# In the first stage, `values` moves up to stand directly behind the scores of the next step

## The chip, the cores and the metric

One NeuronCore of one Trainium2 chip runs the whole program. The metric is the time of one execution on the device in microseconds. TensorE multiplies and transposes, VectorE and ScalarE empty its banks and do the elementwise work, GpSimd does small powers and scalings, SyncE starts the transfers.

## The reference, cut to what matters

Four blocks stand one behind another: a Perceiver cross attention, a routed attention, a linear attention and a routed expert layer. The change is in the first one, for 8 batches of 256 context rows and 256 latents of width 256, with 8 heads of 64:

```python
x = layer_norm(x, ln_x_w, ln_x_b)
latents = layer_norm(latents, ln_l_w, ln_l_b)
q = latents @ Wq
kv = concatenate([x, latents], axis=1) @ Wkv
k, v = split(kv, 2, axis=-1)
...
q = l2norm(q) * q_scale
k = l2norm(k) * k_scale
sim = einsum('bhid,bhjd->bhij', q, k) * 8.0
sim = where(full_mask, sim, max_neg)
attn = softmax(sim, axis=-1)
out = einsum('bhij,bhjd->bhid', attn, v)
return layer_norm(out @ Wo, ln_o_w, ln_o_b)
```

## The kernel before

Each engine has a program of its own, written out by hand in the order in which it is to run. An engine takes its instructions in that order and waits at semaphores that other engines count up (`need(engine, semaphore, value)`), so the order in `step` is the order on the engine.

The first stage runs 64 steps, `g` = 0 to 63: 8 batches `b` of 8 steps `m`. A step handles one pair of heads (`p`, four in a batch) and one half of the 256 queries (`qt`). Its work is a pipeline. TensorE multiplies queries by keys for the pair, one step ahead (`scores_of(g + 1)`, L1886, 64 rows by 128 columns for each head). VectorE adds the mask and takes the maximum (L1545), ScalarE the exponential (L1713), VectorE the reciprocal (L1552), GpSimd scales (L1414). TensorE then turns the probabilities (`transposes_p`, L1894), VectorE copies those of one head out of bank 4 and ScalarE those of the other out of bank 5 (L1557, L1719). In each second step, `values(j)` (L1912) multiplies the turned probabilities of both halves of a head pair by v: 16 matmuls in tiles of 128 rows by 64 columns, all into bank 6, whose result ScalarE copies (L1726).

Between these stands the preparation of the next batch, `n` = `b` + 1, spread over the steps: `project_kq` and `project_v` (L1825, four matmuls each), squares of k and q on ScalarE (L1685), sums of heads on VectorE (L1529), a power on GpSimd (L1409), the norm on VectorE (L1534), `transposes_kq` (L1873) and their copies on ScalarE (L1692, L1695). The batch before is finished in the same steps: `out_project` (L1921) in step 1, first half into bank 7, second half into bank 6; VectorE takes the statistics of both and reads them out (L1562 to L1566, in `out_stats`; the second half is the first thing in its step 2); its normed tokens are turned into bank 6 at the end of step 5 (`transposes_h`, L1819), and ScalarE copies them out (L1703).

Bank 6 is thus used by `values`, by the second half of `out_project` and by the turned tokens. What `values` waits for says so:

```python
need(pe, a_pT[0], NT * j + NT)
need(pe, a_pT[1], NT * j + NT)
need(pe, a_oT, j)
if p == 0:
    need(pe, a_v, KT * b + KT)
    need(pe, a_y, NT * b)
if p == 2:
    need(pe, n_hT, b)
```

`a_y` is counted up by L1566, once for each half of a batch, `n_hT` by L1703, once for a batch. The pair `p` = 0 has its turn in step 2, `p` = 1 in step 4, `p` = 2 in step 6, `p` = 3 in step 0 of the next batch. In batch 7 there is no next batch to prepare, and its steps 2 and 6 hold no projections.

Of the kernel before, what the change touches and what calls it, by code (L numbers as in the profile page):

```python
# [16 lines left out]
NT = S // P  # L17
# [44 lines left out]
def need(eng, sem, value):  # L62

    if isinstance(value, int) and value <= 0:
        return
    eng.wait_ge(sem, value)


def build(nc, io):
# [5 lines left out]
    with ExitStack() as ctx:  # L75
# [1723 lines left out]
        def _(pe):  # L1799
            def transposes_x(b):  # L1800
                need(pe, a_xn, b + 1)
                for dt in range(ND):
                    if b:

                        if dt == 0:
                            need(pe, a_kqT, ITEMS * b)
                        else:
                            need(pe, a_v, KT * (b - 1) + 3)
                    for t in range(KT):
                        last = pe_.transpose(banks[xT_bank(b, dt)][:, P * t:P * t + P], xn_a[:, t, P * dt:P * dt + P],  # L1810
                                             ident[:, :])
                    last.then_inc(a_xT_ps, 1)

            def transposes_h(g, bank, src=None):
                src = h_cur[:, :, :] if src is None else src
                need(pe, n_h, g + 1)
                for dt in range(ND):
                    for t in range(NT):
                        last = pe_.transpose(banks[bank][:, S * dt + P * t:S * dt + P * t + P],  # L1819
                                             src[:, t, P * dt:P * dt + P], ident[:, :])  # L1820
                last.then_inc(n_ps, 1)
# [7 lines left out]
            def project_kq(b, i):  # L1829
                if i == 0:  # L1830
                    need(pe, a_xT, ND * b + ND)
                if b:
                    if i == 0:
                        need(pe, a_v, KT * b)
                    else:
                        need(pe, a_kn, ITEMS * b + i - 1)
                bank = kq_bank(b, i)
                if i < KT:
                    project(bank, i, wkv_a[:, :, 0:INNER], a_kq_ps)
                else:  # L1840
                    project(bank, i - KT + NT, wq_a, a_kq_ps)

            def project_v(b, t):

                if t == 0:
                    if b:
                        need(pe, a_kqT, ITEMS * b + 4)
                    else:
                        need(pe, a_kn, 1)
                if t == 1:  # L1850
                    if b:
                        need(pe, a_kn, ITEMS * b + 5)
                    else:
                        need(pe, a_v, 1)
                if t == 2:
                    need(pe, a_kn, ITEMS * b + 6)
                if t == 3:
                    need(pe, a_v, KT * b + 2)
                project(v_bank(b, t), t, wkv_a[:, :, INNER:], a_v_ps)

            def transposes_kq(b, i):
                need(pe, a_kn, ITEMS * b + i + 1)
                if b:
                    if i == 0:
                        need(pe, a_y, NT * (b - 2) + 1)
                    else:
                        need(pe, a_kqT, ITEMS * b + i)
                    if i == 4:
                        need(pe, a_v, KT * b + 1)
                else:  # L1870
                    need(pe, a_kqT, i - 1)
                for p in range(PAIRS_A):
                    last = pe_.transpose(banks[kqT_bank(b, i)][:, P * p:P * p + P], normed[:, i % 2, P * p:P * p + P],  # L1873
                                         ident[:, :])
                last.then_inc(a_kqT_ps, 1)

            def scores_of(g):

                b, m = divmod(g, STEPS)
                p, qt = divmod(m, NT)  # L1880
                if m == 0:
                    need(pe, a_kqT, ITEMS * b + ITEMS)
                need(pe, a_max, 2 * g)
                for jj in range(2):
                    rows = slice(DH * jj, DH * jj + DH)
                    last = pe_.matmul(banks[2 + jj][:, :], qT_a[rows, b % 2, p, P * qt:P * qt + P],  # L1886
                                      kT_a[rows, b % 2, p, :], start=True, stop=True)
                last.then_inc(a_s_ps, 1)

            def transposes_p(g, jj):  # L1890
                need(pe, a_sc, 2 * g + jj + 1)
                need(pe, a_pT[jj], g)
                for kt in range(KT):
                    last = pe_.transpose(banks[4 + jj][:, P * kt:P * kt + P],  # L1894
                                         prob_ring[g % 2][:, jj, P * kt:P * kt + P], ident[:, :])
                last.then_inc(a_pT_ps, 1)

            def values(j):

                b, p = divmod(j, PAIRS_A)  # L1900
# [8 lines that stand above are left out]
                for kt in range(KT):  # L1909
                    for jj in range(2):  # L1910
                        at = DH * (2 * p + jj)
                        last = pe_.matmul(banks[6][DH * jj:DH * jj + DH, 0:S], v_a[:, b % 2, kt, at:at + DH],  # L1912
                                          probsT[:, jj, S * kt:S * kt + S], start=kt == 0, stop=kt == KT - 1)
                last.then_inc(a_pv, 1)

            def out_project(b, qt):
                need(pe, a_oT, PAIRS_A * b + PAIRS_A)
                if b == 0 and qt == 0:
                    pe.wait_ge(w2_in, 16)
                for p in range(PAIRS_A):  # L1920
                    last = pe_.matmul(banks[7 - qt][:, 0:D], oT_a[:, p, P * qt:P * qt + P], wo_a[:, p, :],  # L1921
                                      start=p == 0, stop=p == PAIRS_A - 1)
                last.then_inc(a_wo_ps, 1)

            def step(g):
                b, m = divmod(g, STEPS)
                n = b + 1
                if m != STEPS - 1:
                    scores_of(g + 1)
                if b and m == 1:  # L1930
                    out_project(b - 1, 0)
                if n < B:
                    if m == 2:
                        project_kq(n, 1)
                        transposes_kq(n, 0)
                    if m == 3:
                        project_kq(n, 2)
                        transposes_kq(n, 1)
                    if m == 5:
                        transposes_kq(n, 3)  # L1940
                        project_kq(n, 5)
                    if m == 6:
                        project_v(n, 1)
                        transposes_kq(n, 4)
                    if m == 7:
                        project_v(n, 2)
                        scores_of(g + 1)
                if g and m % NT == 0:
                    values((g - 1) // NT)
                transposes_p(g, 0)  # L1950
                transposes_p(g, 1)
                if b and m == 1:
                    out_project(b - 1, 1)
                if n < B:
                    if m == 0:
                        project_kq(n, 0)
                    if m == 3:
                        project_kq(n, 3)
                    if m == 4:
                        project_kq(n, 4)  # L1960
                        transposes_kq(n, 2)
                    if m == 5:
                        project_v(n, 0)
                    if m == 6:
                        transposes_kq(n, 5)
                    if m == 7:
                        project_v(n, 3)
                if n + 1 < B and m == 7:
                    transposes_x(n + 1)
                if b and m == 5:  # L1970
                    need(pe, a_oT, PAIRS_A * b + 2)
                    transposes_h(b - 1, 6)
# [59 lines left out]
```

## Time and profile before

| | us |
|---|---|
| median of 3 executions | 757.01 |
| lowest and highest | 756.59, 761.40 |
| the profiled execution | 761.24 |
| its span, first to last instruction | 759.48 |
| its mean granted clock of TensorE | 0.948 of full |

The profile is that of one execution, the one of 761.24 us; times in the rows below count from the start of its span. In the timelines, instructions of one line that follow one another stand in one row with their count; the time in brackets is how long the engine was idle ahead of them, and who ended that.

### The profile page before, as it was taken

How to read it: one execution, taken by the hardware profiler on the slowest of the kernel's cores; microseconds unless marked ns; L12 is line 12 of the kernel's file. 1: busy time of each engine (PE TensorE's matmuls, PEld its weight loads, DVE VectorE, ACT ScalarE, POOL GpSimd, SP SyncE). 2: the span in 40 equal slices, each digit the busy share in tenths (PEclk: the TensorE clock that was granted, in tenths of full speed). 3: DMA queues.
4: the chain of work that ended last, by engine and by line, in shares of the span. 5: the costliest groups of instructions: out<-in, count | busy, mean ns of one | idle time of the engine just before them, and what ended most of it. 6: DMA issues, size and time to landing. Idle time of an engine off the chain costs nothing.

```text
span 759.5 us, 11406 instructions
## 1 busy us (share of the span) xinstructions
PE 682.8 (90%) x3536; PEld 430.4 (57%) x3536; DVE 485.6 (64%) x1322; ACT 364.7 (48%) x950; POOL 353.0 (46%) x608
## 2 busy tenths in 40 slices
PE   1989999999999999999998899999899997742888
PEld 0434555555555556555554667777565655631777
DVE  2445567576675666755758656666559998647923
ACT  1355555655566465555654355545467672100222
POOL 4535557366464674653735455664336563200000
PEclk9999999999999999999999999999999998555799
DMA  8920000000000000000000000003000000000003
GB/s 277 281 69 0 1 1 0 2 0 1 2 1 1 0 1 2 1 1 2 0 1 1 1 2 1 2 1 112 0 1 1 1 1 1 0 0 0 1 1 111
DMA packets 17802, 16.80 MB, mean 22 GB/s; under 512 B 4048, under 2 KB 16848, under 8 KB 17744
## 3 DMA queue, kind: packets, MB, share of 16 engines
q1 hardware_dynamic: 16736, 15.55, 6.3%
q8 instruction: 29, 0.48, 0.3%
q10 hardware_dynamic: 1008, 0.53, 0.2%
q14 instruction: 29, 0.24, 0.1%
HBM read 13.99 MB, written 2.10 MB: 21 GB/s over the span
## 4 chain that ended last, share of the span: by engine, by line
PE 77%; DVE 14%; POOL 3%; issue 3%; ACT 2%; DMA 1%; SPq 0%; POOLq 0%; DVEq 0%; ACTq 0%
PE bank L1825 18%; PE bank L1886 8%; PE bank L1912 8%; PE bank L1894 7%; PE bank L1921 4%; PE bank L971 4%; PE bank L1873 3%; PE bank L997 2%; PE bank L1267 2%; PE bank L1022 2%; PE bank L1302 2%; PE bank L1276 2%; PE bank L982 2%; PE bank L1008 2%; PE bank L1031 2%
## 5 line engine op out<-in xcount | busy, mean ns | idle before, releaser
L1825 PE MATMUL bank<-arena 128*128 128x512 f32 x256 | 125.8, 617 | 3.8 <-ACT arena L1679 2.6
L1409 POOL TENSOR_TENSOR rnorm<-sumsq,half 128x8 f32<-128x8 f32 x48 | 80.0, 1667 | 4.0
L1414 POOL TENSOR_SCALAR probs<-probs,recip_a 128x512 f32<-128x512 f32 x64 | 44.9, 709 | 68.2 <-DVE recip_a L1552 66.8
L1825 PEld LDWEIGHTS bank<-arena 128*128 128x128 f32 x256 | 44.8, 194 | 55.4 <-issue 48.1
L1886 PE MATMUL bank<-arena 64*128 64x512 f32 x256 | 72.3, 641 | 1.9 <-ACT arena L1695 1.0
L1414 POOL TENSOR_SCALAR scores<-scores,recip_a 128x512 f32<-128x512 f32 x64 | 44.1, 696 | 62.9 <-DVE recip_a L1552 60.8
L1713 ACT ACTIVATE probs<-probs,negmax 128x512 f32<-128x512 f32 x64 | 45.8, 721 | 54.6 <-DVE negmax L1545 54.6
L1713 ACT ACTIVATE scores<-scores,negmax 128x512 f32<-128x512 f32 x64 | 45.7, 714 | 54.3 <-DVE negmax L1545 54.3
L1912 PE MATMUL bank<-probsT,arena 128*64 128x256 f32 x512 | 63.8, 392 | 1.8 <-ACT hT_all L1703 1.1
L1545 DVE CUSTOM_DVE_ANT_0 scores<-bank,mask_row 128x512 f32<-128x512 f32 x64 | 41.5, 685 | 31.5 <-PE bank L1886 19.1
L1534 DVE TENSOR_TENSOR arena<-bank,rnorm 128x512 f32<-128x512 f32 x48 | 33.1, 690 | 37.2 <-POOL rnorm L1409 34.8
L1557 DVE COPY probsT<-bank 128x512 f32<-128x512 f32 x64 | 43.9, 685 | 20.1 <-PE bank L1894 19.0
L1719 ACT ACTIVATE probsT<-bank 128x512 f32<-128x512 f32 x64 | 37.9, 592 | 33.8 <-PE bank L1894 33.8
L1545 DVE CUSTOM_DVE_ANT_0 probs<-bank,mask_row 128x512 f32<-128x512 f32 x64 | 41.4, 684 | 19.9 <-PE bank L1886 19.8
L351 POOL TENSOR_SCALAR probs<-probs,recip_b 128x256 f32<-128x256 f32 x64 | 33.2, 531 | 42.8 <-DVE recip_b L527 42.8
L1912 PEld LDWEIGHTS bank<-probsT,arena 128*64 128x64 f32 x512 | 34.9, 139 | 31.9 <-issue 10.2
L1529 DVE TENSOR_REDUCE sumsq<-arena 128x8 f32<-128x512 f32 x48 | 32.6, 680 | 15.2 <-ACT arena L1685 15.2
L793 ACT ACTIVATE probs<-bank,negmax_b 128x256 f32<-128x256 f32 x64 | 29.5, 473 | 23.5 <-DVE negmax_b L522 23.5
L1685 ACT ACTIVATE arena<-bank 128x512 f32<-128x512 f32 x48 | 28.2, 588 | 23.2 <-PE bank L1825 22.8
L1873 PEld LDWEIGHTS bank<-ident,arena 128*128 128x128 f32 x192 | 23.0, 141 | 24.8 <-issue 14.6
L1894 PEld LDWEIGHTS bank<-ident,probs 128*128 128x128 f32 x256 | 28.8, 141 | 14.2 <-issue 9.0
L1894 PE MATMUL bank<-ident,probs 128*128 128x128 f32 x256 | 34.0, 275 | 1.6 <-DVE probsT L1557 1.4
(218 smaller groups left out, 1471.9 us busy)
## 6 DMA issues: line engine op xcount, KB each, us to landing
head_tab<-in_head_weights SPq DMA_DIRECT2D x1, 3072.0 KB
c_all<-in_ctx SPq DMA_DIRECT2D x4, 512.0 KB, 10.0
x_all<-in_x SPq DMA_DIRECT2D x4, 512.0 KB, 10.5
head_tab<-in_L_ffn_experts SPq DMA_DIRECT2D x1, 2048.0 KB, 8.6
out<-x_all SPq DMA_DIRECT2D x8, 256.0 KB, 2.1
arena<-in_L_xattn_Wkv SPq DMA_DIRECT2D x2, 512.0 KB, 9.6
h_all<-in_L_xattn_Wq SPq DMA_DIRECT2D x1, 512.0 KB, 9.9
h_all<-in_L_xattn_Wo SPq DMA_DIRECT2D x1, 512.0 KB, 13.8
```

The source lines that it names most:

```text
L351: last = pool_.tensor_scalar(probs[:, jj, S * t:S * t + S], probs[:, jj, S * t:S * t + S], recip_b[:, jj, t:t + 1], 1.0, ALU.mult, ALU.mult)
L1409: pool_.tensor_tensor(rnorm[:, i, :], sumsq[:, i, :], half[:, 0:HA], ALU.pow).then_inc(a_rn, 1)
L1414: pool_.tensor_scalar(tile, tile, recip_a[:, at:at + 1], 1.0, ALU.mult, ALU.mult).then_inc(a_sc, 1)
L1545: dve_.tensor_tensor_reduce(out=prob_ring[g % 2][:, jj, :], in0=banks[2 + jj][:, :], in1=mask_row[:, :], scale=-8.0, scalar=3e38, op0=ALU. ...
L1557: dve_.tensor_copy(queries_of(probsT[:, 0, :], g % NT), banks[4][:, :].rearrange("p (k n) -> p k n", n=P)) .then_inc(a_pT[0], 1)
L1713: act_.activation(tile, tile, ACT.Exp, bias=negmax[:, at:at + 1], scale=-1.0, accum_out=rowsum[:, at:at + 1]).then_inc(a_ex, 1)
L1719: act_.activation(queries_of(probsT[:, 1, :], g % NT), banks[5][:, :].rearrange("p (k n) -> p k n", n=P), ACT.Copy).then_inc(a_pT[1], 1)
L1825: last = pe_.matmul(banks[bank][:, :], xT_a[:, k, P * t:P * t + P], w[:, k, :], start=k == 0, stop=k == ND - 1)
L1873: last = pe_.transpose(banks[kqT_bank(b, i)][:, P * p:P * p + P], normed[:, i % 2, P * p:P * p + P], ident[:, :])
L1886: last = pe_.matmul(banks[2 + jj][:, :], qT_a[rows, b % 2, p, P * qt:P * qt + P], kT_a[rows, b % 2, p, :], start=True, stop=True)
L1894: last = pe_.transpose(banks[4 + jj][:, P * kt:P * kt + P], prob_ring[g % 2][:, jj, P * kt:P * kt + P], ident[:, :])
L1912: last = pe_.matmul(banks[6][DH * jj:DH * jj + DH, 0:S], v_a[:, b % 2, kt, at:at + DH], probsT[:, jj, S * kt:S * kt + S], start=kt == 0, s ...
```

## The change

In `step` of TensorE's program, the call of `values` goes from its place ahead of the transposes of the probabilities to one directly behind the scores of the next step. Everything that stood between is now behind it: in step 2 `project_kq(n, 1)` and `transposes_kq(n, 0)`, in step 6 `project_v(n, 1)` and `transposes_kq(n, 4)`. In steps 0 and 4, and in all steps of batch 7, nothing stood between.

```diff
@@ -1927,6 +1927,8 @@
                 n = b + 1
                 if m != STEPS - 1:
                     scores_of(g + 1)
+                if g and m % NT == 0:
+                    values((g - 1) // NT)
                 if b and m == 1:
                     out_project(b - 1, 0)
                 if n < B:
@@ -1945,8 +1947,6 @@
                     if m == 7:
                         project_v(n, 2)
                         scores_of(g + 1)
-                if g and m % NT == 0:
-                    values((g - 1) // NT)
                 transposes_p(g, 0)
                 transposes_p(g, 1)
                 if b and m == 1:
```

## Rows read from the trace of the kernel before

**Rows 1.** Busy time by stretch: from:to, length, each engine's busy us, then clock.

```profile
106.19:155.49 49.30, 49.30 (x253) 27.41 (x252) 32.65 (x96) 28.51 (x68) 28.25 (x41) 1.00 0.00 1
```

**Rows 2.** Timeline of TensorE, batch 1, steps 2 and 3: start, length, what.

```profile
106.19 1.13 PE L1886 MATMUL bank<-arena 64*128 64x512 f32 x4
107.25 1.98 PE L1825 MATMUL bank<-arena 128*128 128x512 f32 x4
109.07 0.60 PE L1873 MATMUL bank<-ident,arena 128*128 128x128 f32 x4
109.60 1.95 PE L1912 MATMUL bank<-probsT,arena 128*64 128x256 f32 x16
111.47 1.09 PE L1894 MATMUL bank<-ident,scores 128*128 128x128 f32 x8
...
115.38 0.60 PE L1873 MATMUL bank<-ident,arena 128*128 128x128 f32 x4
115.81 1.04 PE L1894 MATMUL bank<-ident,probs 128*128 128x128 f32 x8
```

**Rows 3.** Timeline of VectorE, batch 1.

```profile
105.91 0.69 DVE L1534 TENSOR_TENSOR arena<-bank,rnorm 128x512 f32<-128x512 f32 x1 [1.08 <-POOL rnorm L1409]
...
108.27 0.48 DVE L1566 SCALAR_TENSOR_TENSOR h_all<-bank,mv_o,h_all 128x256 f32<-128x256 f32 x1
...
114.23 0.69 DVE L1534 TENSOR_TENSOR arena<-bank,rnorm 128x512 f32<-128x512 f32 x1 [1.37 <-POOL rnorm L1409]
...
137.07 0.69 DVE L1557 COPY probsT<-bank 128x512 f32<-128x512 f32 x1 [2.35 <-PE bank L1894]
```

**Rows 4.** Timeline of VectorE, batch 7, step 2.

```profile
400.21 0.48 DVE L1566 SCALAR_TENSOR_TENSOR h_all<-bank,mv_o,h_all 128x256 f32<-128x256 f32 x1
```

**Rows 5.** Timeline of TensorE, batch 7, step 2.

```profile
399.60 1.13 PE L1886 MATMUL bank<-arena 64*128 64x512 f32 x4
400.84 1.95 PE L1912 MATMUL bank<-probsT,arena 128*64 128x256 f32 x16
```

**Rows 6.** Timeline of ScalarE, batch 1, steps 2 and 6.

```profile
110.82 0.57 ACT L1685 ACTIVATE arena<-bank 128x512 f32<-128x512 f32 x1
...
131.87 0.21 ACT L1703 ACTIVATION_READ_ACCUMULATOR hT_all<-bank 128x1 f32 x1
...
134.90 0.67 ACT L1695 ACTIVATE arena<-bank,qk_cols 128x512 f32<-128x512 f32 x1
```

**Rows 7.** Timeline of TensorE, batch 1, step 6 and the end of it.

```profile
131.09 1.13 PE L1886 MATMUL bank<-arena 64*128 64x512 f32 x4
...
133.97 0.60 PE L1873 MATMUL bank<-ident,arena 128*128 128x128 f32 x4
...
136.38 1.09 PE L1894 MATMUL bank<-ident,scores 128*128 128x128 f32 x8
137.31 0.60 PE L1873 MATMUL bank<-ident,arena 128*128 128x128 f32 x4
```

**Rows 8.** Timeline of TensorE, batch 0, steps 2 and 3.

```profile
54.31 1.98 PE L1825 MATMUL bank<-arena 128*128 128x512 f32 x4
58.58 0.80 PE L1873 MATMUL bank<-ident,arena 128*128 128x128 f32 x4 [2.29 <-DVE arena L1534]
59.31 3.44 PE L1912 MATMUL bank<-probsT,arena 128*64 128x256 f32 x16
...
66.58 0.60 PE L1873 MATMUL bank<-ident,arena 128*128 128x128 f32 x4
```

**Rows 9.** Busy time by stretch, columns as in rows 1; the clock is third from the end.

```profile
60.00:62.00 2.00, 2.00 (x13) 1.03 (x12) 1.01 (x3) 1.65 (x4) 0.72 (x2) 0.50 0.01 4
...
420.00:424.00 4.00, 2.58 (x19) 1.94 (x19) 2.53 (x7) 3.07 (x8) 2.95 (x5) 1.00 0.00 0
```

**Rows 10.** Timeline of VectorE, batch 0.

```profile
54.25 0.67 DVE L1557 COPY probsT<-bank 128x512 f32<-128x512 f32 x1
...
64.00 0.69 DVE L1534 TENSOR_TENSOR arena<-bank,rnorm 128x512 f32<-128x512 f32 x1
```

## The prediction

> **What bounds the kernel now.** I began with the busy shares on the first page of the profile, where TensorE stands far ahead of the other engines, and asked next where it has any slack, in the view that gives the busy time of each engine in set stretches. The change touches the first stage alone, and a batch of that stage, measured from the scores of one batch's third step to those of the next, takes 49.30 us, of which TensorE is busy for 49.30 us at full clock [rows 1]; five stretches in a row look so. VectorE is busy for 32.65 us of it, ScalarE for 28.51, GpSimd for 28.25. TensorE is the bound, and every wait that the change brings onto its queue lengthens the stage, unless it takes an idle time away elsewhere. Only the first batch has such an idle time. So the question is not what the moved matmuls cost (the same ones run) but whether their operands are there when they come earlier. For this I took the timelines: TensorE's for the order and the distance from one block's start to the next, then those of VectorE and ScalarE for what `values` waits for.
>
> **Where anything moves.** In steps 0 and 4 nothing stands between the scores and `values`, and in the last batch nothing does in steps 2 and 6, so the order stays there. It moves in step 2 and step 6 of batches 0 to 6: 14 places, in each of which `values` (16 matmuls) passes one projection (4 matmuls) and one set of four transposes. No DMA moves, and the programs of VectorE, ScalarE, GpSimd and SP stay as they are. What TensorE now holds back by its new place is that projection, those transposes, the transposes of the probabilities and the next scores.
>
> **The switch of tile shape.** From a block's start to the next one's, in step 2 of batch 1 [rows 2]: scores 1.06 us, projection 1.82, transposes of K 0.53, `values` 1.87 until the transposes of the probabilities start. One step later the same four transposes come directly before transposes of the probabilities and take 0.43, from 115.38 to 115.81 [rows 2]. So 0.10 us goes with the turn from 128\*128 transposes to the 128\*64 tiles of `values`, and the new order has transposes behind transposes: 0.10 less per place. Projection behind `values` doesn't occur in this stage; its cost lies between 0 and the 0.10 of the turn just read, against a projection behind scores. I take no difference, as it changes tile shape as the old order did; the other end would be 0.10 less, 1.4 us over 14 places. The Trainium skill's page "TensorEngine Tiling (Array Packing)", under "Key Properties", says that a change of tiling mode drains TensorE; by that rule the change saves one of three such drains at each place and would be a small gain (the third rival below has its time); the trace agrees with a price of 0.10 for a turn.
>
> **Step 2 of batches 1 to 6: a new wait.** `values` for the first head pair needs `a_y` at 2b: both output projections of the batch before must have been read from their banks by VectorE, because it writes one of these banks (6). Now it starts at 109.60; behind the scores it would be due at 107.25 [rows 2]. VectorE's second read of L1566 starts at 108.27 and takes 0.48: done at 108.75 [rows 3]. The old order had 0.85 us to spare there, the new one is 1.50 short. To this comes the way from VectorE to the first product. Batch 7 shows it, since its step 2 has `values` directly behind the scores already: that read ends at 400.21 + 0.48 = 400.69 [rows 4], `values` starts at 400.84, and 1.24 us behind the scores in place of 1.06 [rows 5]. So 0.15 us more, and `values` starts at 108.90: a stall of 1.65 us. VectorE comes so late because it waits 1.08 us for GpSimd's power ahead of a norm (L1534 at 105.91 [rows 3]), and then does that norm and the first half's statistics. None of this hangs on what the change moves. In batch 7 VectorE has no such norm to do, which is why it hardly shows there.
>
> Can the stall be given back inside the batch? TensorE had no idle time in it [rows 1], so there is none to give. Can it grow? The projection is now later, and behind it stands a chain: squares on ScalarE, sums on VectorE, power on GpSimd, norm on VectorE, then the next transposes of K. In the trace the projection starts at 107.25, the squares at 110.82 (after the exponentials) [rows 6], and the norm ends at 114.23 + 0.69 = 114.92 [rows 3]: 4.10 us from squares to norm. In the new order the exponentials are long done, so the squares start behind the projection, 1.82 us and some 0.10 after its start, and the norm ends 6.0 us after that start. The transposes come 8.13 us after the projection in the old order, 107.25 to 115.38 [rows 2], and 8.13 - 1.87 - 0.10 = 6.16 in the new. That is level: 0 to 0.1 us, taken as 0. So each batch pays 1.65 - 0.10 = 1.55, and six pay 9.3 us. With the price of the projection at its other end, and no hand-over at all, it would be 1.65 - 0.15 - 0.20 = 1.30, so 7.8.
>
> **Step 6 of batches 0 to 6: about level.** Here `values` for the third pair needs `n_hT` at b, as bank 6 held the transposed tokens, which ScalarE copies out. Scores start at 131.09, so `values` would be due at 132.15 [rows 7]; the copy ends at 131.87 + 0.21 = 132.08 [rows 6], and with 0.15 for the hand-over `values` starts at 132.23: 0.08 late. That is in batches 1 to 6; batch 0 has no such copy. Then 0.10 is saved on the turn. Behind it the transposes of the last K tile (137.31 [rows 7]) need a copy of 0.67 us (134.90 [rows 6]) of the tile before, which was turned at 133.97 with `values` in between, and now has only the transposes of the probabilities to hide in: 0.69 us from the first transpose until a copy can start (136.38 [rows 7] to 137.07 [rows 3]), 0.67 for it and some 0.1 of hand-over, against 0.43 + 0.93 us of cover (136.38 to 137.31 [rows 7]): 0.1 late. So +0.1 per batch in six and none in the first: +0.6, between -0.7 and +1.2.
>
> **Step 2 of batch 0: a gain.** Here TensorE projects at 54.31, then sits idle for 2.29 us until the norm lets the transposes start at 58.58; `values` starts at 59.31 and takes 3.44 us in place of 1.95 [rows 8], since the granted clock stood at 0.50 behind that idle time [rows 9]. Batch 0 has no output projection before it, so `values` waits only for the copied probabilities, done at 54.25 + 0.67 = 54.92 [rows 10]: it starts at about 55.0, the projection follows at 56.9, and the transposes at 58.7 hardly wait any more. That would bring the next step forward by 3.5 us. But the next transposes of K (66.58 [rows 8]) need the norm that ends at 64.00 + 0.69 [rows 10], and this norm hangs on the exponentials and sums of the other engines, not on TensorE. They start at 64.8 at the earliest: 1.8 us of gain, and 1.7 us of idle time moved one step on.
>
> **The sum.** 9.3 + 0.6 - 1.8 = +8.1 us. The profiled execution took 761.24 us (759.48 of span and 1.76 around it), so 769.3 for a like one. It lies 4.2 above the median of 757.01, which I put down to nothing that the change touches; the forecast is the median plus the sum, **765.1 us**, 1.07% slower.
>
> **Rivals.**
> *Clock falls at the new stalls.* A stall of 1.6 us per batch is new to a stage that ran at 1.00 throughout. For: the idle 2.29 us of batch 0 was followed by a stretch at 0.50, that is 1.2 in place of 2.4 GHz, in which 1.95 us of work took 3.44 [rows 8, 9]: 1.5 us per fall. Against: in the 4 us from 420.00 TensorE was busy for only 2.58, so idle for 1.42, and the clock stayed at 1.00 [rows 9]. Six falls would make it 765.1 + 9.0 = 774. The Trainium skill's page "TensorE: Matmul & The Clock Gate", in its part on the HAM clock gate, says that the throttle is the default, which activity lifts and idleness brings back; by that rule a stall can cost more than its own length, and the rows above show one idle time that did and one that didn't. Chance 0.12.
> *The first batch gives back all 3.5 us* if the norm that ends at 64.69 comes earlier by what TensorE gains. Against it speaks that this chain starts behind VectorE's first norm, for which the transposes at 58.58 wait already and which doesn't move. Then 757.0 + 9.3 + 0.6 - 3.5 = 763.4. Chance 0.10.
> *The wait doesn't bite, and the kernel is not slower.* The place is VectorE ahead of L1566. If it didn't lose the 1.08 us to the power on GpSimd, and put 0.57 of the 0.69 us of the norm behind the statistics, the read would be done at 107.1 and `values` would find its bank free [rows 3]. From there on only the saved turns (-1.4) and batch 0 (-1.8) count: 753.8. Against: that wait hangs on work of steps 0 and 1, ahead of everything that moves. Chance 0.06. That the change does nothing at all I exclude: TensorE's matmuls run in the order of the program in every row above.
>
> **How the numbers follow.** The forecast has 0.72. Its bounds: -1.5 (turn and hand-over in step 2), -1.3 or +0.6 (step 6), +1.5 if the typical execution has no clock fall in batch 0 to lose, +1.5 if its idle time of 1.7 us one step later brings the fall there; so +5.3 to +11.7, that is 762.3 to 768.7. The runs before spread from 756.59 to 761.40, which the median of a few can share, so 761 to 771 takes in 8 of 10; outside lie the full clock rival and the one in which nothing bites. About 1% (7.6 us, so 764.6) is what a measurement of this kernel tells from no change; the forecast stands just above it. Slower by over 1%: 0.42 of the 0.72 and the clock rival, 0.54. Within 1%: 0.30, the 0.10 of the first batch and 0.04 of the last rival, 0.44. Faster: the other 0.02 of it.
>
> **What would show it.** In the trace of the changed kernel: TensorE idle for 1.5 to 1.7 us ahead of `values` in step 2 of batches 1 to 6, released by L1566; idle under 0.15 ahead of `values` in step 6; a batch of 50.8 to 51.0 us in place of 49.3; four transposes of K taking 0.43; in batch 0 no long wait before the first transposes of K and one of about 1.7 before the second. I am wrong if the batch still takes 49.3 us, if the granted clock falls inside batches 1 to 6, or if the wait shows at another line.

## The result, and the profile after

The changed kernel took 771.00 us in the median of 4 executions (770.12 to 772.74), against 757.17 before (756.59 to 761.40): ratio 1.0158, 95% interval 1.0120 to 1.0195. It is slower, by 13.8 us where 8.1 were forecast. The profiled execution took 770.97 us, with a span of 769.2.

The view of waits says at once where the change bites. It sums up, for TensorE between 40 and 400 us, whom it waited for, how long in total, how often and at most:

```profile
PE bank L1912 <- DVE h_all L1566: 9.3, 6, 1.6
PE bank L1873 <- DVE arena L1534: 1.6, 1, 1.6
PE bank L1825 <- ACT arena L1692: 1.0, 6, 0.2
PE bank L1886 <- ACT arena L1695: 1.0, 1, 1.0
PE bank L1912 <- DVE probsT L1557: 0.6, 1, 0.6
```

The first line is the wait that was forecast, `values` for L1566, six times and 1.6 us at most. The third line was not forecast: six times, a projection waits for ScalarE's copy of a turned K tile (L1692). The second is the wait of batch 0, which moved one step on.

A batch, from the scores of its third step to those of the next batch, in the view of busy time by stretch, first batch 0, then batch 1 (that of [rows 1], 49.30 us before):

```profile
53.01:104.23 51.22, 48.97 (x249) 26.81 (x248) 29.79 (x86) 29.11 (x69) 30.50 (x45) 1.00 0.00 1
...
104.23:155.69 51.46, 49.67 (x253) 27.76 (x253) 32.47 (x96) 28.64 (x68) 28.18 (x41) 1.00 0.00 1
```

Batch 1 got 2.16 us longer. TensorE is now busy for 49.67 us of it, no longer for all of it, and the clock stays at 1.00. Batches 2 to 5 take 51.46 too, batch 6 takes 48.97 in place of 46.88, and batch 0 takes 51.22, where it took 52.94 before. From the first of these scores to the last ones of the stage that makes +11.1 us.

TensorE's timeline of batch 1, steps 2 and 3, then the ends of steps 5 and 6 (it answers to [rows 2, 7]):

```profile
104.23 1.13 PE L1886 MATMUL bank<-arena 64*128 64x512 f32 x4
106.92 1.95 PE L1912 MATMUL bank<-probsT,arena 128*64 128x256 f32 x16 [1.56 <-DVE h_all L1566]
108.80 1.98 PE L1825 MATMUL bank<-arena 128*128 128x512 f32 x4
110.62 0.60 PE L1873 MATMUL bank<-ident,arena 128*128 128x128 f32 x4
111.05 1.04 PE L1894 MATMUL bank<-ident,scores 128*128 128x128 f32 x8
112.02 1.13 PE L1886 MATMUL bank<-arena 64*128 64x512 f32 x4
113.08 1.98 PE L1825 MATMUL bank<-arena 128*128 128x512 f32 x4
114.99 0.66 PE L1873 MATMUL bank<-ident,arena 128*128 128x128 f32 x4
...
127.56 1.04 PE L1894 MATMUL bank<-ident,probs 128*128 128x128 f32 x8
128.77 1.98 PE L1825 MATMUL bank<-arena 128*128 128x512 f32 x4 [0.17 <-ACT arena L1692]
...
131.12 1.13 PE L1886 MATMUL bank<-arena 64*128 64x512 f32 x4
132.26 1.95 PE L1912 MATMUL bank<-probsT,arena 128*64 128x256 f32 x16
...
136.39 1.04 PE L1894 MATMUL bank<-ident,scores 128*128 128x128 f32 x8
137.47 0.63 PE L1873 MATMUL bank<-ident,arena 128*128 128x128 f32 x4
```

Read it start to start. `values` comes 2.69 us behind the scores. The four transposes take 0.43 (110.62 to 111.05) where they took 0.53. In step 3 the transposes come 1.91 us behind the projection at 113.08, not 1.82, as the norm that they need ends late (114.25 + 0.69 = 114.94 in the rows below). In step 5 the projection comes 1.21 us behind the transposes of the probabilities; before it was 0.87. At the end of step 6 the transposes of K come 1.08 us behind, in place of 0.93.

VectorE in the same batch, the read that `values` waits for, and then what stands behind the later projection (it answers to [rows 3]):

```profile
106.29 0.48 DVE L1566 SCALAR_TENSOR_TENSOR h_all<-bank,mv_o,h_all 128x256 f32<-128x256 f32 x1
...
114.25 0.69 DVE L1534 TENSOR_TENSOR arena<-bank,rnorm 128x512 f32<-128x512 f32 x1 [1.51 <-POOL rnorm L1409]
114.85 0.68 DVE L1545 CUSTOM_DVE_ANT_0 scores<-bank,mask_row 128x512 f32<-128x512 f32 x1
```

The read ends at 106.77 and `values` starts 0.15 later, the hand-over that batch 7 had shown. Further down, the maximum for step 4 (114.85) stands in VectorE's queue behind the norm of the tile that was projected late. The scores for it start at 112.02, so it comes 2.83 us behind them. Before it was this row, for scores at 112.50 [rows 2], 2.33 us:

```profile
114.83 0.68 DVE L1545 CUSTOM_DVE_ANT_0 scores<-bank,mask_row 128x512 f32<-128x512 f32 x1
```

So VectorE is half a microsecond later against TensorE. In the chain that ended last, that half microsecond runs on without a break from this maximum to ScalarE's copy in step 5, by way of VectorE's sums and norms, GpSimd's power (again at 122.65) and ScalarE's exponentials (126.71).

Batch 0, TensorE's timeline (it answers to [rows 8]):

```profile
54.74 1.95 PE L1912 MATMUL bank<-probsT,arena 128*64 128x256 f32 x16 [0.60 <-DVE probsT L1557]
56.62 1.98 PE L1825 MATMUL bank<-arena 128*128 128x512 f32 x4
58.44 0.60 PE L1873 MATMUL bank<-ident,arena 128*128 128x128 f32 x4
...
64.48 0.66 PE L1873 MATMUL bank<-ident,arena 128*128 128x128 f32 x4 [1.60 <-DVE arena L1534]
```

The idle 2.29 us is filled, `values` takes 1.95 us and not 3.44, and 1.60 us of idle time come back one step later.

The chain of work that ended last shows the change of regime in one line. Shares of the span, before and then after:

```profile
PE 77%; DVE 14%; POOL 3%; issue 3%; ACT 2%; DMA 1%; SPq 0%; POOLq 0%; DVEq 0%; ACTq 0%
```

```profile
PE 53%; DVE 23%; POOL 10%; issue 7%; ACT 6%; DMA 1%; DVEq 0%; SPq 0%; POOLq 0%; ACTq 0%
```

A quarter of the span has left TensorE's part of the chain. In batch 1 before, all of the chain was TensorE's. Now it runs through VectorE and GpSimd to L1566 and `values` in step 2, and from the projection of step 2 to that of step 5 through VectorE, GpSimd and ScalarE.

### The profile page after: what moved, and what is told of

It reads as the page before. It is cut to its first block, busy times and chain, and to the rows that moved or that the text cites. A ratio compares the mean times of both kernels' runs of the same rounds, so it can differ in the third digit from the quotient of the medians.

```text
span 769.2 us, 11406 instructions
## 1 busy us (share of the span) xinstructions
PE 682.5 (89%) x3536; PEld 431.3 (56%) x3536; DVE 484.4 (63%) x1322; ACT 364.9 (47%) x950; POOL 352.0 (46%) x608
## 4 chain that ended last, share of the span: by engine, by line
PE 53%; DVE 23%; POOL 10%; issue 7%; ACT 6%; DMA 1%; DVEq 0%; SPq 0%; POOLq 0%; ACTq 0%
PE bank L1825 11%; POOL rnorm L1409 5%; PE bank L1912 5%; PE bank L1886 4%; PE bank L971 4%; PE bank L1894 3%; PE bank L1267 2%; ACT scores L1713 2%; PE bank L997 2%; PE bank L1022 2%; PE bank L1302 2%; PE bank L1276 2%; PE bank L1008 2%; PE bank L1031 2%; PE bank L982 2%
## 5 line engine op out<-in xcount | busy, mean ns | idle before, releaser
L1912 PEld LDWEIGHTS bank<-probsT,arena 128*64 128x64 f32 x512 | 36.7, 136 | 47.7 <-issue 25.4
L1719 ACT ACTIVATE probsT<-bank 128x512 f32<-128x512 f32 x64 | 37.9, 592 | 13.8 <-PE bank L1894 12.9
L1407 POOL TENSOR_SCALAR sumsq<-sumsq 128x8 f32<-128x8 f32 x48 | 11.6, 242 | 55.2 <-DVE sumsq L1529 54.1
```

The lines of the kernel that those rows point to most:

```text
L1719: act_.activation(queries_of(probsT[:, 1, :], g % NT), banks[5][:, :].rearrange("p (k n) -> p k n", n=P), ACT.Copy).then_inc(a_pT[1], 1)
```

## The experiments

The theory after this profile: the loss has two parts. One is the wait for L1566 ahead of `values` in step 2. The other comes from the projection that now stands behind `values`, so that the chain behind it reaches VectorE's queue late; it shows as time lost in steps 3 and 5. Its rival: the losses in steps 3 and 5 are echoes of the stall itself, and go with it.

### Each place by itself

`values` moved in step 2 alone:

```diff
+                early = m == 2
+                if g and m % NT == 0 and early:
+                    values((g - 1) // NT)
...
-                if g and m % NT == 0:
+                if g and m % NT == 0 and not early:
```

> values is moved in step 2 alone (7 places); step 6 is as before. Theory: step 2 carries nearly all of the loss: 1.56 us idle ahead of values, minus 0.10 of the turn, then 0.09 in step 3 and 0.36 in step 5 behind the projection that came later; a batch of 51.2 to 51.3 us against 49.30 before and 51.46 with the whole change; about 1 us less in all than the whole change, 769 to 770 us. Rival: step 6 has a share of its own in the loss (its values wait for the copied tokens), then a batch is under 50.8 and the time under 767.

771.24 us, ratio 1.0150 (1.0110 to 1.0190), 51.29 us per batch. The waits of TensorE are the same five as with the whole change. Step 2 carries nearly all of the loss, 1.99 of the 2.16 us per batch; a share of step 6 that would leave a batch under 50.8 us is not there. The time is a microsecond over what was expected.

`values` moved in step 6 alone (`early = m == 6` in the same edit):

> values is moved in step 6 alone (7 places); step 2 is as before. Theory: 0.08 us idle ahead of values, 0.10 saved on the turn, 0.1 to 0.15 behind it at the next transposes of K: a batch of 49.3 to 49.5 us, 757 to 758.5 us in all. The wait of 0.17 us in step 5 stays away. Rival: step 6 carries a part of the 2.16 us per batch: then 49.8 us or more per batch, and 760 us.

759.87 us against 759.61 of before beside it, ratio 1.0009 (0.9988 to 1.0029), 49.45 us per batch: 0.15 more. The time lies above the expected 757 to 758.5, as that of before beside it does. TensorE, batch 1, step 6:

```profile
128.44 1.13 PE L1886 MATMUL bank<-arena 64*128 64x512 f32 x4
129.58 1.95 PE L1912 MATMUL bank<-probsT,arena 128*64 128x256 f32 x16
131.46 1.98 PE L1825 MATMUL bank<-arena 128*128 128x512 f32 x4
133.28 0.60 PE L1873 MATMUL bank<-ident,arena 128*128 128x128 f32 x4
133.72 1.04 PE L1894 MATMUL bank<-ident,scores 128*128 128x128 f32 x8
134.80 0.63 PE L1873 MATMUL bank<-ident,arena 128*128 128x128 f32 x4
```

`values` comes 1.14 us behind the scores, 0.08 over the usual 1.06; the turn saves 0.10; the last transposes come 1.08 behind those of the probabilities, 0.15 late. That is the step 6 of the prediction nearly to the number. The same profile shows something else: this execution had no stretch at 0.50 in batch 0, though `values` stands in step 2 where it stood before and TensorE was idle as long:

```profile
57.51 0.66 PE L1873 MATMUL bank<-ident,arena 128*128 128x128 f32 x4 [2.28 <-DVE arena L1534]
58.09 1.95 PE L1912 MATMUL bank<-probsT,arena 128*64 128x256 f32 x16
```

So `values` took 1.95 us at full clock, and batch 0 took 51.37 us, not 52.94. Of that 0.08 us is the price of step 6, so an order as before without the fall would take some 51.29 us. Step 2 by itself took 8.80 us here and 10.45 with the fall.

`values` moved in step 2 of batch 0 alone (`early = g == 2`):

> values is moved in step 2 of batch 0 alone (1 place), where TensorE had an idle time. Theory: the idle 2.29 us ahead of the first transposes of K is filled, 1.6 us of it come back one step later; batch 0 is 1.7 us shorter than in the profile of before with its stretch at 0.50, but only some 0.3 shorter than in an execution without it; batches 1 to 6 at 49.30. Time 756.5 to 757, no difference that can be told. Rival: batch 0 keeps the full gain of 3.5 us: 753.5 to 755 us.

757.81 us, ratio 0.9979 (0.9956 to 1.0001). Batch 0 takes 51.15 us: 1.8 less than with the fall, and some 0.14 less than the 51.29 without it. Batches 1 to 5 take 49.31. The rival with the full 3.5 us falls here: 1.63 us of idle time stand ahead of the second transposes of K.

### The dose of the stall

On VectorE, the statistics of the first half go ahead of the norm that waits for GpSimd; TensorE as in the changed kernel:

```diff
-                if n < B and m == 1:
-                    unit_norm(n, 0)
                 if b and m == 1:
                     out_stats(b - 1, 0)
+                if n < B and m == 1:
+                    unit_norm(n, 0)
```

> The changed kernel, and on VectorE the statistics of the first half of the output projection go ahead of the norm that waits for GpSimd (they fill that wait). L1566 for the second half is then done about 1.1 us earlier, so the idle time ahead of values in step 2 falls from 1.56 to about 0.5 us. Theory: the 0.36 us in step 5 and the 0.09 to 0.15 in step 3 come from the projection that now stands behind values, not from the stall, so they stay: a batch of 50.3 to 50.5 us, about 765 us in all. Rival: they come from the stall and go with it: 49.9 us per batch and 761 to 762 us. Second rival: the wait ahead of values is not that of L1566: then the 1.56 us stay.

763.66 us, ratio 1.0061 (1.0035 to 1.0087). The view of waits, and a batch in the view by stretch:

```profile
PE bank L1912 <- DVE h_all L1566: 2.9, 6, 0.5
...
PE bank L1825 <- ACT arena L1692: 1.0, 6, 0.2
```

```profile
103.34:153.75 50.41, 49.68 (x253) 27.76 (x252) 32.47 (x96) 28.64 (x68) 28.27 (x41) 1.00 0.00 1
```

The batch is shorter by 1.05 us, which is what the stall lost (1.56 to 0.50) within 0.01. The wait for L1692 has not moved.

The statistics of both halves ahead of the norm (in batches 1 to 6 the norm goes into step 2, behind `out_stats(b - 1, 1)`):

```diff
-                if n < B and m == 1:
-                    unit_norm(n, 0)
                 if b and m == 1:
                     out_stats(b - 1, 0)
+                if n < B and not b and m == 1:
+                    unit_norm(n, 0)
...
                 if b and m == 2:
                     out_stats(b - 1, 1)
+                if n < B and b and m == 2:
+                    unit_norm(n, 0)
```

> The changed kernel, and on VectorE the statistics of both halves go ahead of that norm. L1566 for the second half is done about 0.2 us earlier still, some 0.2 to 0.3 us idle ahead of values. Theory (the later projection causes the waits of steps 3 and 5): 50.1 to 50.3 us per batch, 763 to 764 us. Rival (the stall causes them): 49.6 to 49.7 us, 760 us. A dose for the first wait either way: 1.56, 0.5, 0.3 us idle.

763.89 us, ratio 1.0062 (1.0036 to 1.0088). Two lines were added in VectorE's `step`, so the lines of ScalarE and TensorE behind it have numbers higher by 2:

```profile
PE bank L1914 <- DVE h_all L1566: 1.8, 6, 0.3
...
PE bank L1827 <- ACT arena L1694: 1.0, 6, 0.2
```

```profile
103.72:153.91 50.19, 49.67 (x253) 27.76 (x253) 32.48 (x95) 28.65 (x68) 28.28 (x41) 1.00 0.00 1
```

Again 0.22 us less per batch for 0.21 less of stall, and the wait for the copy unchanged. In time the two can't be told apart. Over three doses, 1.56, 0.50 and 0.29 us, step 3 takes 6.15 to 6.16 us and step 5 takes 6.82 to 6.84, measured from scores to scores. So what steps 3 and 5 lose doesn't come from the stall: the rival falls. It also shows that the wait ahead of `values` is that of L1566 and that the batch pays all of it, but for 0.01 us.

### `values` behind the projection

The kernel before, with `values` one place up in step 2 only, so that the projection keeps its time:

```diff
                     if m == 2:
                         project_kq(n, 1)
+                        values((g - 1) // NT)
                         transposes_kq(n, 0)
...
-                if g and m % NT == 0:
+                if g and m % NT == 0 and (m != 2 or n == B):
```

> The kernel before, with values in step 2 one place up only: behind the projection, ahead of the transposes of K (7 places); step 6 as before. values is due 1.82 us later than in the changed kernel, at 1.06 + 1.82 us behind the scores, just after L1566 is done (2.56 us behind them). Theory: no stall at values, no wait in steps 3 and 5, as many turns of tile shape as before: 49.30 us per batch in batches 1 to 6; in batch 0 values fills the idle time, 51.2 us there. Time as with batch 0 alone, 756 to 758 us. Rival (what costs is that the transposes of K come later): 49.7 us or more per batch and 760 us or more.

757.07 us, ratio 0.9979 (0.9956 to 1.0001), 49.28 us per batch. All waits of TensorE between 40 and 400 us:

```profile
PE bank L1873 <- DVE arena L1534: 2.1, 2, 1.7
PE bank L1886 <- ACT arena L1695: 1.0, 1, 1.0
```

Both stand in or ahead of batch 0. The projection in its old place has taken away the wait in step 5 along with the one for L1566; the transposes of K, which come later here too, cost nothing. This and the doses together show that it is the place of the projection that steps 3 and 5 pay for.

### The same kernels once more

> The kernel before, once more. The profile of before was one of its long executions (761.24 us, median 757.17). Theory: the usual execution lacks the stretch at clock 0.50 in batch 0 (1.5 us) and perhaps others later, so the change was measured against a shorter run than the one I summed against. A profile near 757 then shows a clock of 1.00 throughout batch 0, values taking 1.95 us there, and less time at 0.50 in all. Rival: the same stretches at 0.50 are there, and the 4 us lie in the waits of the later stages. Batches 1 to 6 at 49.30 us in both. Time 757, ratio 1.00.

759.92 us against 759.61 of the runs beside it, ratio 1.0003 (0.9974 to 1.0032). Over these 35 executions of one kernel the times lie between 756.2 and 762.7. The profile was one of 761.80 us and has the stretch at 0.50 in batch 0 and one at 550 us, as the first profile of before. So the theory could not be seen in this kernel itself, for lack of a profile near 757. Those near 756.5 report a mean granted clock of 0.952 to 0.954, those near 761 one of 0.948.

> The changed kernel once more, beside the others on this chip. Theory: batches 1 to 6 at 51.46 us in every execution and no stretch at clock 0.50 in the first stage; 770 to 773 us, some 11.5 us over the median of before, which lies at 757 to 760 as the stretches at 0.50 fall. Rival (the clock falls at the new stalls in some executions): runs of 774 us and more.

772.01 us (768.79 to 772.79) against 758.38 of 18 runs of before, ratio 1.0178 (1.0146 to 1.0209). Batches of 51.46 us again, no stretch at 0.50 in the first stage in either profile, and no run of 774.

> values moved in step 2 of batch 0 alone, in more executions. Theory: no execution has the stretch at 0.50 in batch 0, which some executions of before have; the structural gain is only some 0.1 us, so the gain is the mean of those falls: ratio 0.997 to 0.999, under 1%. Rival: no gain at all, 1.000.

757.57 us against 760.55, ratio 0.9964 (0.9948 to 0.9980): faster than both kernels, by 0.4%. Eleven of its twelve executions have a clock of 0.952, where 15 of the 23 of before have one of 0.948. Batch 0 itself is only some 0.15 us shorter than without the fall (51.13 against 51.29), so most of the 3.0 us must come from elsewhere. These clocks point to falls that don't happen: the one in batch 0 is worth 1.65 us, and the profiles of this kernel lack the stretch at 550 us too, which both profiles of before have. Why that one stays away in a stage that the edit doesn't touch is not shown.

> values one place up in step 2, behind the projection, in more executions. Theory: the same as with batch 0 alone, ratio 0.997 to 0.999, since batches 1 to 6 take 49.3 us as before. Rival: 1.000.

757.95 us, ratio 0.9981 (0.9961 to 1.0000): the same within what can be told.

## Why the prediction was right, and where it was not

The direction, the place and the engine were right: TensorE had no slack in batches 1 to 6, and `values` ran into a wait for VectorE's read of bank 6. By its steps:

- *The new wait in step 2.* Forecast 1.65 us of delay against the due start; measured 106.92 - 104.23 - 1.06 = 1.63. With the turn saved, 1.55 was forecast for step 2; from the scores to the transposes of the probabilities it took 6.82 us against 5.28 before, +1.54. To the next scores it is +1.48 (7.79 against 6.31), as the transposes of the probabilities gain another 0.06 by standing behind transposes (0.97 us to the scores in place of 1.03), which the prediction did not count. The 0.15 us of hand-over, taken from batch 7, held.
- *The turn of tile shape.* 0.10 saved where the transposes stand behind one another, and a projection behind `values` takes 1.82 us as behind scores (108.80 to 110.62): the end of the bound that was chosen. The Trainium skill's "TensorEngine Tiling (Array Packing)", "Key Properties", has a drain at each change of tiling mode; the trace agrees with 0.10 us for the one that could be seen by itself. At that price it decides nothing here.
- *Step 6.* Forecast 0.08 late, 0.10 saved, 0.1 late behind it, +0.1 in all; measured 0.08, 0.10 and 0.15, and +0.15 per batch with step 6 alone. Batch 0, for which nothing was forecast here, pays 0.08 too (8.55 us for step 6 in place of 8.47).
- *Batch 0.* Forecast -1.8 against an execution with the fall of the clock, and by the bound of +1.5 some -0.3 against one without it: measured -1.7, and -0.15 against step 6 alone, which had no fall (51.22 against 51.37 us). The 1.7 us of idle time one step later came as 1.60, with no fall behind it.
- *"Can it grow?" is the step that failed.* It took the chain behind the later projection as 0 to 0.1 us and followed it only to the next transposes of K. Measured from scores to scores, step 3 takes 6.15 in place of 6.00 us, which is just over that bound, and step 5 takes 6.83 in place of 6.48. The chain doesn't end at the transposes: VectorE's maximum stands behind that norm in the same queue, ScalarE's exponentials behind the maximum, and behind these the next tiles' sums, powers and norms and ScalarE's copies. In step 5 a projection needs such a copy, because it writes the bank that the copy reads (7). VectorE kept its times to within 0.03 us over all this (that maximum at 114.83 and 114.85, the one for step 6 at 125.97 and 126.00), so what it was late against TensorE's scores, 0.50 us, came out as 0.15 in step 3 and 0.35 in step 5. In the trace of before the pair in step 5 had next to no time to spare, and one could have read it there, first in ScalarE's timeline and then in TensorE's:

```profile
128.11 0.57 ACT L1692 ACTIVATE arena<-bank 128x512 f32<-128x512 f32 x1
```

```profile
127.89 1.04 PE L1894 MATMUL bank<-ident,probs 128*128 128x128 f32 x8
128.76 1.96 PE L1825 MATMUL bank<-arena 128*128 128x512 f32 x4
```

The copy ended at 128.68, 0.08 us ahead of the projection (0.11 in the second profile of before), which is little more than a hand-over takes (0.06 in the changed kernel, from 128.14 + 0.57 for that copy to 128.77; the prediction had only the 0.15 of VectorE's read). The wait was there with a length of next to zero, so that no view of waits named it. 0.5 us per batch in six batches, 3.0 us, is what the forecast lacks within the profile (+8.1 against +11.1). A batch of 50.8 to 51.0 us was named as a sign; it took 51.46.

- *The sum against the median.* The sum was read from an execution of 761.24 us and added to a median of 757.01. This leaves 2.7 of the 13.8 us. The fall of the clock in batch 0 of that execution is worth 1.65 us (step 2 takes 10.45 with it and 8.80 without); the prediction had it as an upper bound (+1.5) and did not take it. Behind the last scores of the stage, the profile of before is 1.18 us longer than that of the changed kernel (345.46 against 344.28); it has another stretch at 0.50 there, at 550 us, and the changed kernel's has none. The two make 2.8, which would fill the gap if the executions near 757 lack both. This stays open, as none of them was profiled.
- *The range.* 771.00 is the very end of the stated 761 to 771. The terms of the sum with all their bounds reached only to 768.7; the rest of the range was added for the scatter of before. That the result is still inside is luck and not the mechanism.
- *The rivals.* The clock did not fall at the 1.56 us stalls in any of the three profiles of kernels that have them, and no time lay at 774. The Trainium skill's "TensorE: Matmul & The Clock Gate", in its part on the HAM clock gate, has idleness bring the throttle back; the trace agrees for the idle time of batch 0 in both profiles of before (2.29 and 2.26 us), and with 2.28 us in the profile of step 6 alone the clock stayed. The first batch's full 3.5 us and the hidden wait did not come.

## What to carry to other kernels

On an engine without slack, a block that is moved up is dated by its latest operand, and the blocks that it passes are moved down by its own length: follow both, the second one through every queue that its result enters until a step with time to spare is reached. A wait of length zero stands in no list of waits; to find it, compare the end of each producer with the start of its consumer. Where an engine does idle, as in batch 0 here, move the block in that place alone; here that was worth some 0.15 us, and 1.65 more where the clock would have fallen.

## What the runs showed of the hardware that was not expected

The same idle time in batch 0 was followed by a stretch at half clock (1.2 GHz) in two profiles of before (2.29 and 2.26 us) and by none in that of step 6 alone (2.28 us); 1.56 us, six times over, was followed by none. Executions of one and the same kernel differ by up to 6.5 us (756.2 to 762.7), and the mean granted clock goes with it: of those 35, the ones below 757 report 0.952 to 0.954 and the ones above 758.8 report 0.947 to 0.950. A difference of 0.4% between two orders of the program can so be the clock's for the most part.
